# Graph convolution and edge attention: the edge MLP held channel-major and run whole ahead of the first convolution

## The edit

Ahead of the first layer, the variance of its output is found per edge as a quadratic form of the four inputs, on DVE; its reciprocal root multiplies the inputs `E3x`. The inputs of 32 tiles are turned at once to 128 rows (seven transposes in all), and the first-layer weights stand block-diagonally in 128 rows (`Wd1b`). One loop then runs both layers, with channels on the partitions; `DT` holds (channels, edges). The variances of the second layer come from two-column products in `bank[7]`. A second loop spreads the reciprocal roots on POOL, turns them on TensorE, multiplies on DVE and takes the GELU in place on ACT. Both loops stand ahead of convolution 1; nothing of the MLP is left behind it. Several row loads are cut at a multiple of 16 rows, and the constants are made on DVE ahead of the wait for the rows.

```diff
+    SPANS1 = ((0, FULL1 // 16 * 16), (FULL1 // 16 * 16, FULL1))
...
-                sp.dma_start(rows_i[0:FULL1, q, P:2 * P],
-                             v[P * P:P * P + FULL1 * P].rearrange("(t p) -> t p", p=P)).then_inc(s_rows, 16)
+                for lo, hi in SPANS1:
+                    sp.dma_start(rows_i[lo:hi, q, P:2 * P],
+                                 v[(P + lo) * P:(P + hi) * P].rearrange("(t p) -> t p", p=P)).then_inc(s_rows, 16)
...
             # POOL
-            each(pool, step, 3, 1, ahead=3)
+            for g in (-3, -2):
+                step(Group(None, g))
+            def spread_rstd(g):
+                wait(pool, m2["turn"], g - 2)
+                pool.tensor_copy(rstd_rows[g.parity], mst[:, 1, bass.ds(g.times(MT), MT)].unsqueeze(2)
+                                 .broadcast_to([P, MT, C])).then_inc(m2["spread"].sem, 1)
+            pool.wait_ge(s_rstd, 3)
+            each(pool, spread_rstd, 0, 0, MG)
+            each(pool, step, 1, 1, ahead=3)
...
             # ACT, one chunk of the first loop, and the second loop
+                    act.activation(mg[e.parity], bank[e.parity][:, :], ACT.Gelu, scale=mcol["g1"][:, :],
+                                   bias=mcol["b1"][:, :]).then_inc(m1["gelu"].sem, 1)
+                    act.activation(mq[g.parity][:, :, :].rearrange("p t c -> p (t c)"), chunk_of_DT(g), ACT.Square)\
                         .then_inc(m1["square"].sem, 1)
...
+            act.activation(mst[:, 0, :], bank[7][:, 0:MG * MT], ACT.Sqrt, bias=eps_col[:, :]).then_inc(s_root, 1)
+                wait(act, m2["norm"], g)
+                act.activation(chunk_of_DT(g), chunk_of_DT(g), ACT.Gelu,
+                               scale=mcol["g2"][:, :], bias=mcol["b2"][:, :]).then_inc(m2["gelu"].sem, 1)
...
-            layer2(*LAYER2[1])
             conv(2)
...
-            act.wait_ge(s_mvar, 2)
-            act.activation(mst[:, 2, :], mst[:, 1, :], ACT.Sqrt).then_inc(s_mroot, 1)
-            def step(g):
-                wait(act, m3["turn"], g)
-                act.activation(DT[:, bass.ds(g.times(MT // 2), MT // 2), :], ... ACT.Gelu, ...)
-            each(act, step, 0, 0, MG)
...
             # TensorE, one chunk of the first loop
+                    for q in range(PAIRS):
+                        t = e.slot(4) * MT + 2 * q
+                        mm = pe.matmul(bank[e.parity][:, q * P:q * P + P],
+                                       Wd1b[:, t:t + 2, :].rearrange("k t c -> k (t c)"),
+                                       e3T[:, bass.ds(e.block(), 1), :].rearrange("k t e -> k (t e)"),
+                                       start=True, stop=True)
+                    mm.then_inc(m1["layer1"].sem, 1)
...
+                    pe.matmul(bank[2 + g.parity][:, :], Wd2[:, :, :].rearrange("k t c -> k (t c)"), mg[g.parity],
+                              start=True, stop=True).then_inc(m1["layer2"].sem, 1)
...
+                    for q in range(PAIRS):
+                        mm = pe.matmul(bank[7][:, bass.ds(e.times(MT, 2 * q), 2)],
+                                       mq[e.parity][:, 2 * q:2 * q + 2, :].rearrange("p t c -> p (t c)"),
+                                       halves[:, :], start=True, stop=True)
+                    mm.then_inc(m1["var"].sem, 1)
...
             # TensorE, the second loop
+                for q in range(PAIRS):
+                    tr = pe.transpose(bank[g.parity][:, q * P:q * P + P],
+                                      rstd_rows[g.parity][:, 2 * q:2 * q + 2, :].rearrange("p t c -> p (t c)"),
                                       ident[:, :])
+                tr.then_inc(m2["turn"].sem, 1)
...
             # DVE: the quadratic form, 12 operations of 128x200, then
+            V_.tensor_tensor(Wd1b[:, :, :], bank[5][:, 0:C].unsqueeze(1).broadcast_to([P, P // 4, C]),
+                             own_tile[:, :].unsqueeze(2).broadcast_to([P, P // 4, C]), ALU.mult).then_inc(s_cm, 1)
+            V_.reciprocal(mst[:, 2, :], mst[:, 1, :]).then_inc(s_rstd, 1)
+            V_.tensor_tensor(E3x[:, :, :], E3x[:, :, :], mst[:, 2, :].unsqueeze(2).broadcast_to([P, MG * MT, 4]),
+                             ALU.mult).then_inc(s_rstd, 1)
...
             # DVE, the first loop and the second
+                V_.tensor_scalar(chunk_of_DT(g), bank[2 + g.parity][:, :], bd2[:, :], None, ALU.add)\
+                    .then_inc(m1["keep"].sem, 1)
...
+                V_.tensor_tensor(chunk_of_DT(g), chunk_of_DT(g), bank[g.parity][:, :], ALU.mult)\
+                    .then_inc(m2["norm"].sem, 1)
```

More of the change, by code:

```diff
@@ L85, in from_end, with block @@
             else per * (groups - 1 - self.off) + plus
+    def block(self):
+        assert self.h is None or UNROLL == 4
+        return self.off // 4 if self.h is None else self.h + self.off // 4
     def within(self, n, first=0):
@@ L127, in build @@
     MG = -(-TILES // MT)
-    LAYER2 = ((0, MG - 6), (MG - 6, MG))
+    PAIRS = MT // 2
+    BLOCKS = -(-MG // 4)
+    LAST = MG * MT * 4 - (BLOCKS - 1) * P
     TAILP = (N - (NGROUPS - 1) * NG) // NPP
@@ L168, in build @@
         bias = [sb(f"bias{i}r", [P, C]) for i in (1, 2)]
-        Wd1 = sb("Wd1blocks", [4 * MT, MT, C])
+        Wd1 = sb("Wd1rows", [4, 1, C])
         Wd2 = sb("Wd2blocks", [P, 2, C])
-        bd2 = sb("bd2r", [P, 1, C])
-        mcol = {n: sb(f"{n}c", [P, 1]) for n in ("g1", "b1", "g2", "b2")}
+        mcol = {n: sb(f"{n}c", [P, 1]) for n in ("g1", "b1", "g2", "b2", "bd2")}
+        bd2 = sb("bd2_centred", [P, 1])
+        halves = sb("halves", [P, 2])
+        mean64 = sb("mean64", [C, P])
+        Wd1T = sb("Wd1T", [C, 4])
+        repeat4 = sb("repeat4", [4, P // 4, 4])
+        own_tile = sb("own_tile", [P, P // 4])
+        Wd1sq = sb("Wd1sq", [C, 4, 4])
+        gram = sb("gram", [P, 4, 4])
+        gram2 = sb("gram2", [P, 4, 4])
         wsum = sb("wsum", [P, 2, MT])
@@ L262, in build @@
         be = [conv_mem.take([P, TPG, 2 * C]) for _ in (0, 1)]
-        mx = [mlp_mem.take([P, MT * C]) for _ in (0, 1)]
         mg = [mlp_mem.take([P, MT * C]) for _ in (0, 1)]
         mq = [lnc, lnq]
-        e3T = [nhT[0:4 * MT, i * P:i * P + P] for i in (0, 1)]
+        Wd1b = mlp_mem.take([P, P // 4, C])
+        e3T = mlp_mem.take([P, BLOCKS, P])
+        rstd_rows = [mlp_mem.take([P, MT, C]) for _ in (0, 1)]
         att_mem = Arena()
@@ L279, in build @@
         XT = [att_mem.take([P, EG]) for _ in (0, 1)]
-        mx3 = [att_mem.take([P, MT * C]) for _ in (0, 1)]
         rec.append(att_mem.take([P, TPG, C]))
@@ L295, in build @@
         COLS = len(turns)
-        ROW_LOADS = 16 * 19
-        MLP_WEIGHTS = 16 * (2 + 1 + 2 * len(mcol))
+        ROW_LOADS = 16 * 25
+        RESTARTS = 16 * 7
+        MLP_WEIGHTS = 16 * (2 + 2 * len(mcol))
         WEIGHTS = 16 * (2 * (K + 4) + 6)
+        CONSTANTS = 12
+        QUAD = 17
         bank = [ctx.enter_context(nc.psum_tensor(f"bank{i}", [P, 512], F32)) for i in range(8)]
@@ L349, in half_of, with chunk_of_DT @@
             return slice(g.parity * TPG, g.parity * TPG + TPG)
[L352 to L355, removed]
+        m1 = signals("mlp", "layer1 gelu layer2 keep square var")
+        m2 = signals("mlp_out", "spread turn norm gelu")
+        s_gram, s_quad = sem("gram_by_PE"), sem("quadratic_form")
+        s_root, s_rstd = sem("mlp_roots"), sem("mlp_reciprocals")
+        s_e3 = sem("inputs_turned")
+        s_e3a, s_e3d = sem("inputs_kept_by_ACT"), sem("inputs_kept_by_DVE")
+        def chunk_of_DT(g):
+            return DT[:, bass.ds(g.times(PAIRS), PAIRS), :].rearrange("p t e -> p (t e)")
         def end_of(eng, steps_, n=G):
@@ L418, in _ @@
             sp.dma_start(rows_i[1:P, 2, 0:P], dst[P - 1:P * P - 1].rearrange("(t p) -> t p", p=P)).then_inc(s_rows, 16)
-            sp.dma_start(rows_i[0:FULL1, 2, P:2 * P],
-                         dst[P * P - 1:P * P - 1 + FULL1 * P].rearrange("(t p) -> t p", p=P)).then_inc(s_rows, 16)
+            for lo, hi in SPANS1:
+                sp.dma_start(rows_i[lo:hi, 2, P:2 * P],
+                             dst[(P + lo) * P - 1:(P + hi) * P - 1].rearrange("(t p) -> t p", p=P)).then_inc(s_rows, 16)
             sp.dma_start(rows_i[FULL1:FULL1 + 1, 2, P:P + REST],
@@ L424, in _ @@
             sp.dma_start(rows_i[:, 3, 0:P], dst[1:P * P + 1].rearrange("(t p) -> t p", p=P)).then_inc(s_rows, 16)
-            sp.dma_start(rows_i[0:FULL1, 3, P:2 * P],
-                         dst[P * P + 1:P * P + 1 + FULL1 * P].rearrange("(t p) -> t p", p=P)).then_inc(s_rows, 16)
+            for lo, hi in SPANS1:
+                sp.dma_start(rows_i[lo:hi, 3, P:2 * P],
+                             dst[(P + lo) * P + 1:(P + hi) * P + 1].rearrange("(t p) -> t p", p=P)).then_inc(s_rows, 16)
             sp.dma_start(rows_i[FULL1:FULL1 + 1, 3, P:P + REST - 1],
@@ L432, in _ @@
                 sp.dma_start(d[0:P * P].rearrange("(t p) -> t p", p=P), rows_r[:, k, 0:P]).then_inc(s_rst, 16)
-                sp.dma_start(d[P * P:TILES * P].rearrange("(t p) -> t p", p=P),
```

(198 more changed lines are left out.)

64 lines of the change are left out of this document (25 added, 39 removed).

## The program it belongs to

```python
h = max(layernorm(x), 0)
x = x + spline_conv(max(spline_conv(h, W1, ...), 0), W2, ...)     # segment_max over dst
h = max(layernorm(x), 0)
d = gelu(layernorm(edge_attr_3 @ Wd1 + bd1) * g1 + b1)            # 25,000 x 3 -> 64
d = gelu(layernorm(d @ Wd2 + bd2) * g2 + b2)                      # 64 -> 64
logits = (h @ W1)[dst] - (h @ W2)[src] + d
e = exp(logits - segment_max(logits, dst)[dst])
a = e / segment_sum(e, dst)[dst]
x = x + segment_sum(a * ((h @ W3)[src] + d), dst)
```

## The kernel as it stood

| what | value |
|---|---|
| median of the runs | 1833.41 us |
| profiled execution, span | 1831.4 us |
| PE / DVE / POOL / ACT busy | 83% / 81% / 67% / 40% |
| TensorE's granted clock, 34.4 to 86 us | 0.51 of full |
| the same, 92 to 132 us | 0.81 of full |
| PE busy, 34.4 to 86 us | 46.47 of 51.6 us |
| chain that ended last | PE 34%, POOL 11%, issue 8%, DVE, DMA and ACT 3% each |

### One profiled run, no edit

The page is one execution under the profiler, slowest core; times in us unless marked ns, Lnnn a source line. Parts: engine busy times, 40 slices in busy tenths (PEclk is TensorE's granted clock), DMA queues, the critical chain, the costliest instruction groups (busy, mean ns, idle before and its releaser), DMA issues.

```text
span 1831.4 us, 33936 instructions
## 1 busy us (share of the span) xinstructions
PE 1524.8 (83%) x7745; PEld 989.1 (54%) x7745; DVE 1481.5 (81%) x2831; ACT 732.2 (40%) x1841; POOL 1228.0 (67%) x1207
## 2 busy tenths in 40 slices
PE   2977888888888986999999999997777767667764
PEld 1264566566656665777777777775443334334432
DVE  3688999999999985999999999986777667666664
ACT  2463333333333323323322333223655545554553
POOL 4004777777777757777777777751577777777776
PEclk8588999999999997999999999998999999998998
DMA  5993444444444534887777777773233332333230
GB/s 99 164 110 65 101 104 107 100 106 101 106 105 101 106 73 124 242 233 231 228 225 221 227 227 226 233 221 88 60 80 67 80 67 68 69 77 69 67 73 19
DMA packets 408085, 232.10 MB, mean 127 GB/s; under 512 B 305989, under 2 KB 381958, under 8 KB 408046
## 3 DMA queue, kind: packets, MB, share of 16 engines
q1 hardware_dynamic: 311730, 151.97, 31.2%
q0 software_dynamic: 44864, 65.52, 16.4%
q10 hardware_dynamic: 51452, 14.18, 6.1%
HBM read 141.71 MB, written 92.64 MB: 128 GB/s over the span
## 4 chain that ended last, share of the span: by engine, by line
PE 34%; POOL 11%; issue 8%; DVE 3%; DMA 3%; ACT 3%; POOLq 0%; DVEq 0%; ACTq 0%; SPq 0%
PE bank L980 17%; POOL gath L581 6%; POOL out_dram L588 6%; PE bank L973 3%; PE bank L1039 2%; PE bank L1022 2%; DMA gath<-M,gidx 2%; PE bank L1101 2%; PE bank L1011 2%; PE bank L1031 1%; PE bank L1000 1%; PE bank L1048 1%; DMA arena<-T 1%; PE bank L1120 1%; DVE arena L1570 1%
## 5 line engine op out<-in xcount | busy, mean ns | idle before, releaser
L980 PE MATMUL bank<-Wk,arena 128*128 128x320 f32 (+1 forms) x2352 | 657.6, 465 | 56.9 <-ACT arena L762 56.9
L980 PEld LDWEIGHTS bank<-Wk,arena 128*128 128x128 f32 (+1 forms) x2352 | 328.0, 189 | 304.6 <-issue 223.3
L581 POOL DMA_INDIRECT gath<-T,gidx x392 | 387.1, 988 | 146.9 <-issue 111.1
L581 POOL DMA_INDIRECT gath<-in_x_dram,gidx x196 | 197.3, 1007 | 161.1 <-ACT gidx L679 102.3
L581 POOL DMA_INDIRECT gath<-M,gidx x196 | 213.5, 1089 | 124.9 <-issue 55.8
L762 ACT ACTIVATE arena<-bank 128x256 f32<-128x256 f32 (+1 forms) x392 | 169.6, 433 | 308.3 <-PE bank L973 307.8
L588 POOL DMA_INDIRECT T<-srow,sidx x196 | 214.6, 1095 | 79.4 <-issue 66.8
L1348 DVE TENSOR_TENSOR arena<-bank,A 128x320 f32<-128x320 f32 x392 | 191.6, 489 | 66.4 <-PE bank L980 59.2
L588 POOL DMA_INDIRECT out_dram<-srow,sidx x196 | 199.8, 1019 | 61.3 <-issue 60.7
L973 PE MATMUL bank<-ident,arena 128*128 128x128 f32 x980 | 171.7, 274 | 10.6 <-DVE arena L1328 10.5
L973 PEld LDWEIGHTS bank<-ident,arena 128*128 128x128 f32 x980 | 124.6, 142 | 41.5 <-issue 7.3
(11 more groups left out here) (185 smaller groups left out, 2738.8 us busy)
## 6 DMA issues: line engine op xcount, KB each, us to landing
arena<-T SPq DMA_DIRECT2D x48, 816.0 KB
T<-arena SPq DMA_DIRECT2D x96, 272.0 KB
T<-zero ACTq DMA_DIRECT2D x1, 13281.2 KB, 103.9
B<-arena SPq DMA_DIRECT2D x49, 256.0 KB
arena<-B SPq DMA_DIRECT2D x49, 256.0 KB, 3.8
arena<-in_x_dram SPq DMA_DIRECT2D x48, 256.0 KB, 4.1
out_dram<-arena SPq DMA_DIRECT2D x48, 256.0 KB, 3.5
begins_cut<-begins_d SPq DMA_DIRECT2D x49, 128.5 KB, 3.5
```

Of the source, the lines that this page charges most:

```text
L581: pool.indirect_dma_start(out=gath[slot][:, j, k, 0:width], out_offset=None, in_=table, in_offset=bass.IndirectOffsetOnAxis(gidx[slot][:, ...
L980: return pe.matmul(bank[2 + r][:, 0:KO], ZT[q][rows, chunk, :], Wk[n - 1][rows, weights].rearrange("p k o -> p (k o)"), start=start, stop= ...
```

## Measured

New time over old: 0.9907, so faster.

After the change the kernel takes 1817.4 us (median of four runs, 1814.92 to 1817.89), beside 1833.31 us for the kernel before: a ratio of 0.9907, 95% interval 0.9888 to 0.9925. The profiled execution has a span of 1815.4 us, 16.0 less than the 1831.4 of before.

What follows compares the result with a forecast made beforehand. The prediction took TensorE to bound the first loop and POOL's copies to pace the second. Its terms, +20 - 9 - 2 - 11 = -2 us, gave 1831 us, in a range of 1809 to 1857.

Steps and rivals of the forecast that it cites:

- the outcome given a chance of 0.30: Whole kernel: faster by over 0.5%, chance 0.30.
- the one given 0.40: Whole kernel: time within 0.5% of before, chance 0.40.
- +20 for the MLP ahead of convolution 1: From the rows to convolution 1: 133 us instead of 113, so convolution 1 starts about 20 us later.
- -9 for the row loads: Row loads at the start: cut at 16 rows, they may land 9 us sooner, their issue having stalled.
- -2 between the convolutions: Six MLP chunks between the convolutions, mostly behind the gathers: removing them gains 2 us.
- -11 at the attention: After convolution 2: gathers used about 11 us sooner, as nothing stands between them and the attention.
- set-up: Ahead of the first loop: 8 us for the columns, some 15 for quadratic form, roots, weights and turning.
- first loop: Both MLP layers ahead of convolution 1: bounded by TensorE, 25 chunks of 3.0 us, 79 us with slow start and filling.
- roots and second loop: Behind the first loop, ahead of convolution 1: 6 us for the second roots, 25 for the second loop.
- POOL's copies: In the second loop: they set its pace at an estimated 1 us each; at 1.5 us the total is 1844.
- The rival of the lower clock: First loop stays at TensorE's lower clock: adds about 70 us, giving 1900; slower outcomes together had chance 0.30.

## Review

### Why the prediction came out as it did

The prediction was 1831 us, no change that matters, in a range of 1809 to 1857; the measured 1817.4 lies in it, but on the faster side, by 0.93%: the outcome given a chance of 0.30, not the one given 0.40. The sum was +20 for the MLP ahead of convolution 1, -9 for the row loads, -2 between the convolutions and -11 at the attention, -2 in all. Measured in the trace: +1.3, -11.1, +0.5 (in which convolution 1 and 2 are held too) and -7.1, with 0.3 at the end: -16.0. The first two terms were forecast 20.8 us too slow and the others 6.7 too quick, so it is in part luck that the total missed by only 14.

**The main cause of the gain is the cut of the row loads.** The rows are first used at 13.87 us instead of 24.95, 11.1 of the 16.0 us. With the cut alone in the old kernel the time was 1819.1 us beside 1832.7, 13.6 less; with the cut undone in the new kernel it was 1826.05, 8.7 more than the 1817.4 of the whole change, and 6.7 less than before. So the cut is the larger part either way by the medians, though the runs without it spread by 10 us, and the two parts overlap. The prediction held that the loads' issue stalled for 4 to 6 us several times and that a cut at 16 rows would bring the rows 9 us sooner. It had the mechanism and 9 of the 11 us: with the cut alone the last row load is issued by 10.42 us instead of 20.67.

**The term that was mis-sized is the MLP ahead of convolution 1.** The prediction added up set-up, first loop, roots and second loop to 133 us from the rows to convolution 1; it is 117.1. The old stretch was taken as 113 and is 115.8, which is 3 more. The set-up was right: 23 us forecast, 23.5 measured. The first loop was put at 79 us, with 3.0 a chunk of eight tiles, and took 69.1, with 2.65: four 128-column products cost 0.97 where 1.06 was counted, and the two-column products with their weight loads 0.81 where 1.0 was estimated, because the busy times of separate records overlap when the engine follows on itself. The roots and the second loop were put at 31 us and took 24.5. There POOL's copies were to set the pace at an estimated 1 us each; a copy took 0.61, and a later chunk 0.8, with POOL, TensorE and DVE waiting for one another in turn.

**The rival of the lower clock did not come.** The prediction gave 1900 us for the case that weight loads and two-column products leave TensorE at its lower clock through the first loop. The first loop ran at a granted clock of 1.00, the old first stage at 0.51. In the old kernel, first-layer products over 128 rows, 96 of them zeros, were enough to bring the clock to 0.88 and the time from 1832.7 to 1810.5 us. That is more than the 15.9 us that the whole change gained. With the row cut as well the old kernel took 1799.8. So the channel-major form ahead of convolution 1 is not what made the kernel faster: the stretch from the rows to convolution 1 took 117.1 us with it and 115.8 with the old form, and against the old form with the cut and 128 rows the new kernel is 17.6 us slower by the medians. What the new MLP gained, it gained at the attention. The prediction saw the lower clock in the old stage, but asked only whether the new loop would have it too, and never priced the old stage without it.

**The attention's start was right in kind, and too large.** The last normalisation is gone, and the first sum comes 8.7 us after the first gather instead of 19.2: 10.4 sooner, where 11 were forecast on the ground that nothing would stand between the gathers and their use. That left out what the removed work did for TensorE. Its transposes had run up to the attention; now TensorE waits there, 13.1 us and after a short turn 4.1 more, and its granted clock is 0.78 instead of 1.00 over the first 24 us, with a 512-column product at 1.92 us instead of 1.11. By the fourth group 3.3 us are lost. When idle products filled the wait, the clock was 1.00 and the first three groups took 27.4 us instead of 30.4. With the row cut undone in the new kernel they took 28.1 after a wait as long, so the size of the loss differs between kernels.

**Between the convolutions nothing was gained.** The second convolution's first sum did come sooner, 12.2 us after its first gather instead of 14.9, but its next ones wait for gathers, and from convolution 1's first operation to the attention's first gather it takes 1135.3 us where it took 1134.8. The two microseconds that were forecast did not reach the end.

### What to carry to other kernels

Take a change apart before crediting its largest part: here a cut of some loads gave most of the gain, and a padding with zeros in the old kernel gave more (22.2 us) than the whole change (15.9). Where a stage runs at TensorE's lower clock, price it at the upper one first, since that is the form to beat. And work that is taken off a waiting engine may have kept its clock up: compare the granted clock of the stage that follows.

### What the runs showed of the hardware that was not expected

- TensorE, busy for 57.5 of 64.1 us with products over 32 rows, had a granted clock of 0.51; the same products over 128 rows, busy for 34.1 of 44.6 us, had 0.88, although the added rows were zeros.
- Loads of 67 rows issued as 64 and 3 brought the rows 11.0 us sooner, with more loads issued; issues that took up to 5.70 us no longer stalled.
- After waits of 13.1 and 4.1 us TensorE took 1.92 us for a 512-column product that takes 1.11 at the upper level; in the kernel with the row cut undone, after 13.5 and 3.4 us, it took 1.62.
- Products of two columns with 128-column weights cost nearly as much as those of 128 columns: 0.81 us against 0.97 for four.
